# A transformer layer on eight cores: one more pending PV matmul, and a projection filler with two yields fewer

**Trace summary.** The page is one execution under the profiler, slowest core; times in us unless marked ns, Lnnn a source line. Parts: engine busy times, 40 slices in busy tenths (PEclk is TensorE's granted clock), DMA queues, the critical chain, the costliest instruction groups (busy, mean ns, idle before and its releaser), DMA issues.

```text
span 918.1 us, 11460 instructions; the slowest of 8 cores (909.1 to 918.1 us)
## 1 busy us (share of the span) xinstructions
PE 710.5 (77%) x3433; PEld 297.2 (32%) x3433; DVE 281.8 (31%) x675; ACT 354.2 (39%) x769; POOL 186.3 (20%) x304
## 2 busy tenths in 40 slices
PE   0499999995278888977878787968888888857656
PEld 0244444442133333322323232323333333323222
DVE  2443333202135324332232323232313132342342
ACT  0141414130035555453545455555666667400000
POOL 2000000001045233341222222312222222203311
PEclk9999999998555557968788897989899999977797
DMA  8990200003910000000010100000001010111001
GB/s 164 214 202 19 76 21 4 1 1 54 152 69 1 1 1 24 24 24 23 24 47 1 47 12 35 24 24 25 24 1 46 1 47 1 46 46 46 24 24 46
DMA packets 15131, 38.18 MB, mean 42 GB/s; under 512 B 3401, under 2 KB 3425, under 8 KB 15073
## 3 DMA queue, kind: packets, MB, share of 16 engines
q0 software_dynamic: 7616, 11.67, 8.3%
q1 hardware_dynamic: 7457, 25.79, 7.8%
HBM read 39.68 MB, written 8.39 MB: 52 GB/s over the span
## 4 chain that ended last, share of the span: by engine, by line
PE 70%; DVE 11%; ACT 7%; issue 6%; DMA 4%; POOL 2%; DVEq 0%; SPq 0%; ACTq 0%; POOLq 0%
PE ps_pv L412 15%; PE ps_sp L428 9%; PE ps_w L543 7%; PE ps_sp L255 6%; PE ps_pv L255 6%; PE ps_u L428 4%; PE ps_w L614 4%; ACT xnt_a L435 4%; PE ps_bf L239 4%; PE ps_pv L614 4%; PE ps_sp L282 3%; PE ps_w L282 3%; DMA xf_a<-wffn 2%; ACT xf_a L435 2%; PE ps_w L593 1%
## 5 line engine op out<-in xcount | busy, mean ns | idle before, releaser
L435 ACT ACTIVATE xnt_a<-ps_sp 128x512 bf16<-128x512 f32 (+3 forms) x285 | 142.2, 538 | 141.6 <-PE ps_sp L428 108.5
L428 PE MATMUL ps_sp<-q_fm,k_fm 64*128 64x512 bf16 (+3 forms) x427 | 138.7, 406 | 38.7 <-ACT xnt_a L435 23.5
L412 PE MATMUL ps_pv<-xnt_a,v_on 128*66 128x512 bf16 (+3 forms) x356 | 112.5, 420 | 4.2 <-POOL xnt_a L442 3.7
L428 PE MATMUL ps_u<-q_fm,k_fm 64*128 64x512 bf16 (+2 forms) x213 | 86.7, 407 | 35.0 <-ACT xf_a L435 23.3
L442 POOL TENSOR_TENSOR xnt_a<-xnt_a,tri_sb 128x128 bf16<-128x128 bf16 x142 | 57.9, 428 | 273.9 <-ACT xnt_a L435 273.0
L435 ACT ACTIVATE xf_a<-ps_u 128x512 bf16<-128x512 f32 (+3 forms) x142 | 75.9, 535 | 64.4 <-PE ps_sp L428 56.6
L412 PE MATMUL ps_pv<-xf_a,v_on 128*66 128x512 bf16 (+3 forms) x284 | 89.6, 413 | 2.1 <-POOL xf_a L442 1.5
L435 ACT ACTIVATE xf_a<-ps_sp 128x512 bf16<-128x512 f32 (+3 forms) x142 | 71.1, 540 | 47.9 <-PE ps_sp L428 23.9
L442 POOL TENSOR_TENSOR xf_a<-xf_a,tri_sb 128x128 bf16<-128x128 bf16 x114 | 46.3, 425 | 151.2 <-ACT xf_a L435 149.9
L428 PEld LDWEIGHTS ps_sp<-q_fm,k_fm 64*128 64x128 bf16 x427 | 32.8, 96 | 126.6 <-issue 123.0
L214 ACT ACTIVATE ln_t<-mv,eps_t 128x1 f32<-128x1 f32 x32 | 9.3, 291 | 162.0 <-DVE mv L209 162.0
(11 more groups left out here) (73 smaller groups left out, 755.5 us busy)
## 6 DMA issues: line engine op xcount, KB each, us to landing
xf_a<-x SPq DMA_DIRECT2D x32, 512.0 KB, 3.4
y<-xf_a SPq DMA_DIRECT2D x16, 512.0 KB, 2.6
wq_a<-wqkv POOLq DMA_DIRECT2D x3, 2048.0 KB, 39.3
wq_a<-wproj POOLq DMA_DIRECT2D x1, 2048.0 KB, 20.2
xf_a<-wffn POOLq DMA_DIRECT2D x4, 512.0 KB, 26.7
bias_a<-bqkv POOLq DMA_DIRECT2D x1, 512.0 KB, 56.2
bias_a<-bffn POOLq DMA_DIRECT2D x1, 512.0 KB, 60.9
bias_a<-bproj SPq DMA_DIRECT2D x1, 512.0 KB, 10.2
```

Of the source, the lines that this page charges most:

```text
L412: e.matmul(ps_pv[hd][0:66, off * 128:512], v_on[:, ki2, 66 * hh:66 * hh + 66], chunk(cb)[:, 0:ncol], start=st, stop=sp),
L428: e.matmul(sbanks[sb][:, off * 128:512], k_fm[hp:hp + 64, hc, ki * 128:(ki + 1) * 128], q_fm[hp:hp + 64, hc, g * 512 + off * 128:(g + 1) * ...
L435: e.activation(chunk(cb)[:, 0:ncol], sbanks[sb][:, off * 128:512], AF.Exp, bias=0.0, scale=0.125),
```

**Old kernel.**

| | before |
|---|---|
| time, median of 2 runs | 916.2 us (916.07 to 916.34) |
| profiled execution: time | 919.64 us |
| profiled execution: span of the slowest core | 918.1 us |
| PE busy | 710.5 us (77%) |
| ACT busy | 354.2 us (39%) |
| DVE busy | 281.8 us (31%) |
| POOL busy | 186.3 us (20%) |

**Task.**

```python
# x: (8, 2048, 1024) f32, 16 heads of 64
x = x + attn(layernorm(x), Wqkv, bqkv, Wproj, bproj)   # causal softmax attention
h = layernorm(x)
x = x + h @ W.T + b + (h @ V_r) @ C.T                  # V_r, C: rank 32
```

**Patch.** The list of pending chunks is popped down to five instead of four, and the projection filler no longer yields in the middle of each half, so that it runs eight matmuls in one step instead of four.

```diff
             def pop_pv(drain=False):
                 nonlocal m_pv_last
-                while len(pend) > 4 or (drain and pend):
+                while len(pend) > 5 or (drain and pend):
                     cb2, off2, ncol2, gate2, ki2, hd2 = pend.pop(0)
...
                                waits=[m_aoT, m_wproj, r_psw] if (half == 0 and kc == 0) else [],
                                sig="pe" if (half == 1 and kc == KC - 1) else None)
-                    if kc == 3:
-                        yield
                 yield
             r_aoT[i2] = mmp
```

**Forecast.** The prediction took the tensor engine (PE) to set the pace in the attention groups, with repeated stops for ACT's exponentials. From 916.2 us it took 14 us off and added 6 us for empty steps: about 908 us, within 899 to 917.

**Effect.** The kernel now needs 2.8% less time.

The kernel after takes 891.27 us (median), before 916.2 us; the ratio is 0.9719, with a 95% interval of 0.97 to 0.9738. The ratio leaves out one execution of each kernel (945.18 and 925.98 us) that fell into a slower state of the chip. One profiled execution, which took 892.84 us, has a span of 891.3 us on its slowest core.

The account below looks back on a forecast made before the run.

Parts of the forecast that it names:

- 14 us: Attention groups: two sums of score-matmul waits for ACT's exponentials, less small waits, taken as coming off the path, some 14 us.
- four stops within the window: Between 420 and 590 us ACT stands four times at the second layer norm's logarithm awaiting mean and variance, 12.3 us.
- in group 1 (eight steps) the two jobs still spill: Group 1, eight filler steps per pair: feed-forward job and projection still run into the next pair; no size given.
- holding five instead of four probability chunks moves next to nothing: Pending chunks: nine buffers still suffice, and a chunk is reused only after a matmul already ahead in PE's order.
- Some 16 new steps without a filler: Two more empty steps per projection, some 16 at 0.4 us, cost 6 us.
- The burst: Projection matmuls, 379 ns each, come eight at a time, about 3.0 us; starving ACT in every pair would give about 922 us.

**Why the prediction was wrong.**

Here 2.3 is pair 3 of group 2, both counted from 0; the kernel has 32 such pairs of heads, and fillers are the projection and feed-forward jobs that run a step at a time between a pair's score matmuls. Half clock is time at a granted clock of 0.50.

**The main cause, and the part that was right.** Four times the second layer norm's logarithm, on ACT, waited 3.8 us for statistics that were issued one pair too late, and PE then waited 4.5 to 4.8 us for banks to put its scores in. The forecast put 14 us on it. With nothing moved but the statistics of these four projections, the kernel took 902.5 us beside 917.7 us, 15 us less; in the whole change the four pairs (2.2, 2.4, 2.6 and 3.0) lost 17.6 us, the larger part of what the change brought. The mechanism was right. Its size was short because the 14 us are the three long PE waits between 420 and 590 us; the fourth, 4.51 us in pair 3.0, lies behind that window and was left out. The forecast also counted four stops within the window, 12.3 us: three are of this kind, and the fourth, 0.9 us in pair 2.0, is not; it grew to 2.2 us.

**The step that failed: "in group 1 (eight steps) the two jobs still spill".** The forecast took the spill of group 1's fillers into the next pair as unchanged. They do spill, but by two or three steps less, and one of them no longer. In its place pairs 1.7 and 2.0, the last of group 1 and the first of group 2, lost 10.7 us (46.6 to 35.9). The kernel before had three PE waits about there, 2.34 us at the end of pair 1.6 for masks behind a bias add on GpSimd, 1.84 us in pair 1.7 for transposes behind the normalization and 4.46 us in pair 2.0 for a bank behind the evacuation; the kernel after has none of them. Pair 1.6 gained nothing by it: PE waits 2.11 us for ACT there instead, and the pair is 0.9 us longer. Within pairs 1.7 and 2.0 the waits of over 0.7 us fell from 7.9 to 2.3 us, and the time at half clock from 26.1 to 6.8 us; what each of the two is worth is not shown. Where the waits were the same and half clock alone was 5.1 us less (core 5 of the kernel with the earlier statistics), the two pairs were 1.7 us shorter. With only two empty steps taken out of one earlier feed-forward job, projections and depth as before, these two pairs lost 15.1 us and the kernel 9.3 us: position alone does it.

The Trainium skill's page "TensorE: Matmul & The Clock Gate" (section "HAM oscillation — how this bites in real kernels") tells of waits for DMA behind which the next work starts at half rate. This trace shows half clock behind waits for other engines: pair 1.7 was at a granted clock of 0.64 behind waits of 2.34 and 1.84 us, and at 1.00 without them. The waits alone do not set it: with only the depth changed they were 2.12 and 1.85 us, and the pair was at 0.74.

**The second step that failed: "holding five instead of four probability chunks moves next to nothing".** With five pending chunks and all yields kept, the kernel took 910.2 us beside 917.7 us. The forecast asked whether buffers suffice and who waits for them; it did not ask what stands ahead of the last score matmuls. At full clock a pair ends a fixed time after its last scores (2.09 us in pair 2.5 with four chunks and with five, by way of the exponential and the mask), so a PV matmul moved behind them costs nothing, and the pair is 0.21 us shorter, one matmul. At half clock the matmul is paid: the end of pair 2.0 went from 2.91 to 3.33 us. Five chunks everywhere but at the last pop before those scores took 917.7 us beside 915.8, no gain; five at that pop alone took 912.0, half of it. What is left of the 7 us goes with how much half clock each kernel drew, and that is not settled.

**The cost came out in total.** Some 16 new steps without a filler were put at 6 us. With only the projections' yields taken out, the 26 pairs away from the two gains took 407.6 us instead of 401.6. The eight projection pairs of groups 2 and 3, where the forecast saw those steps, make some 3.5 us of it; the six of them whose time at half clock stayed the same are 0.6 to 0.9 us longer each. The burst was misread: eight matmuls of 379 ns were taken as 3.0 us, but they overlap, and in the kernel after eight of them take 1.89 us:

```profile
525.84 1.89 PE L543 MATMUL ps_w<-wq_a 128*128 128x512 bf16 x8 [0.24 <-DVE xf_a L637]
```

With the fifth chunk as well, the 26 pairs took 402.4 us, so the cost came back; half clock over all pairs was also less, 139 us instead of 150, and how much of it that is was not separated.

Put right, the sum over the pairs in the profiled executions is 17.6 and 10.7 us less and 0.8 us more, 27.5 us; the median times differ by 25 us, those of the two profiled executions by 26.8 us.

**What to carry to other kernels.**

When a filler's number of steps changes, write down for each step of the loop which job runs there, before and after, and look at every job that crosses an iteration's boundary: what it leaves on an in-order engine stands before or behind the boundary's own work, and a two-step shift can be worth more than the work moved (here 15.1 us in two pairs). At the end of an iteration, find the chain that sets the end and count what the busy engine does ahead of that chain's first link; work that can go behind it is free as long as the chain lasts longer than that work, which here held at full clock and not at half.

**What the runs showed of the hardware.**

The price of half clock is less than its share. Pairs 2.3 and 2.5 of the kernel before hold the same steps; at mean granted clocks of 0.92 and 1.00 they took 21.95 and 20.75 us, 1.2 us apart. Pair 2.3 itself took 20.75 us at 1.00 in the kernel with two empty steps taken out of an earlier job. By the Trainium skill's page "TensorE: Matmul & The Clock Gate" (section "Terms") the penalty is the throttled time times the share of pulses withheld; the estimate by it is 0.08 of 21.95, 1.8 us. The measurement is lower. A likely reason, not tested, is that a part of a pair is a wait for ACT, whose exponentials had a median of 0.59 to 0.60 us in both pairs.
